# Context keys and values prepared in pieces between the steps of the first two attentions; x loaded first; one score buffer; unread matmuls

## The chip, the cores and the metric

The kernel runs on one core of one Trainium2 chip. The metric is device time in microseconds (us) of one execution. Three executions of the kernel before took 651.27, 659.06 and 651.32 us; their median is 651.32 us.

## What is computed

Eight sequences of 64 tokens with 256 features (x), and for each a context of 1601 rows of 256 features, go through two layers:

```
x = x + L0_xattn(layernorm(x), ctx, ctx)   # causal: only the first 64 context rows count
x = x + L0_attn(layernorm(x))              # keys and values through a 64-wide latent
x = x + L0_ffn(layernorm(x))               # 32 experts, top 4, and a shared one
x = x + L1_xattn(layernorm(x), ctx)        # 16 query heads, one key and value head of 16, all 1601 rows
x = x + L1_attn(layernorm(x))              # causal attention with a layer norm behind it
x = x + L1_ffn(layernorm(x))               # 8 experts of width 1024, the best one per token
```

`L1_xattn` multiplies each context by `Wkv` (256 x 32), which gives 16 key and 16 value columns per context row. This product does not depend on x, so it can be made at any time ahead of `L1_xattn`. The kernel keeps the keys as three bf16 parts in six groups of columns (`ctx_kT`), and the values in float32 (`ctx_v`).

## The kernel before

Each engine runs one program, written out by hand in order; semaphores tie the programs together. An engine that waits holds up everything behind it in its program. All 512 tokens are one tile: 128 partitions by 4 groups. In the names, `0x`, `0a` and `1a` are the attentions `L0_xattn`, `L0_attn` and `L1_attn`; `m0` and `m1` are the two expert stages; `mq` is `L1_xattn`.

**The first stretch.** SyncE (SP) loads the constants and then the eight contexts through a ring of three buffers (L286 to L290): a context is loaded when the projection three places ahead is done. The weights of the later stages (`wall`, from column 4 D, L291) and the zeroing of a scratch tensor stand behind the last context on the same queue. ScalarE (ACT) issues x, the 64 context rows, biases and the first weights (L466 to L472).

Per context b the work is: `kv_project` (TensorE, L1014), a copy to SBUF on ACT (L474), `kv_turn` (four transposes, L1025), a copy on ACT (L481), the split into bf16 parts on VectorE (DVE, L686) and the doubling of parts on GpSimd (POOL, L374), `keys_turn` (13 transposes, L1034), and a copy of the turned keys by ACT (L490) and DVE (L698). Eight contexts are pipelined over three of these steps in one loop (L1172). The front of `0x` (layer norm, queries, keys, values) is a Python generator whose four steps are put in rounds 1 to 4 of that loop, with two PSUM banks (6 and 7) for it. The back of `0x` follows when all eight contexts are done (L1186 to L1189).

**An attention.** `attn_front` (L1057) turns the normalised x, then multiplies queries, keys, values. `attn_back` (L1103) goes over four groups of 128 tokens in six rounds: round i has `scores(i)`, `turn_probs(i - 1)` and `values(i - 2)`. Scores of group t lie in PSUM banks 0 and 1 or 2 and 3 by turns, so the scores of two groups can be there at once. DVE takes a maximum and a difference (L762, L765), ACT an exponential (L534), TensorE transposes (L1132), ACT and DVE copy half each (L540, L772), TensorE multiplies by the values (L1142), DVE normalises (L777, L778). At the end y is turned (L1159) and multiplied by the output weights (L1163), and DVE adds x.

**Layer norm.** DVE makes mean and variance (L707, L710), POOL the root (L389, L390), DVE the scaled rows (L718). TensorE then turns them (`turn_x`, L1045).

## Time and profile before

| what | us |
|---|---|
| median of the three runs shown | 651.32 |
| the profiled execution | 657.39 |
| its span, first to last instruction | 655.2 |

The mean granted TensorE clock of that execution is 0.886 of full speed (1.2 GHz is half, 2.4 GHz full). All stretches below are read from this one profiled execution; times are from the start of its span. The rows on which the prediction rests are gathered behind the diff.

### The profile page before, as it was taken

Reading aid. Unit: us, or ns where it says so; the run is one execution under the profiler, and the core shown is the slowest. Engines: PE = TensorE matmul, PEld = TensorE weight load, DVE = VectorE, ACT = ScalarE, POOL = GpSimd, SP = SyncE. Lnnn points to the kernel's source line nnn. Section 1 sums busy time; section 2 is a strip of 40 time slices with the busy share of each in tenths; the row PEclk is TensorE's granted clock in tenths of the full one; section 3 lists DMA queues with packets and bytes.
Section 4 is the critical chain, followed back from the end, with each engine's and each line's share of the span. In section 5 each row is a group of like instructions: output and inputs, shape, how many; then the busy total and the mean of one; then the engine's idle time right before and its main releaser. Section 6 shows DMA issues by size and latency. Waiting matters only on the chain.

```text
span 655.2 us, 14637 instructions
## 1 busy us (share of the span) xinstructions
PE 513.8 (78%) x6254; PEld 357.8 (55%) x6254; DVE 344.9 (53%) x688; ACT 286.6 (44%) x467; POOL 98.2 (15%) x160
## 2 busy tenths in 40 slices
PE   1399585774599999967999999999597530999991
PEld 0146363353266666543576677666355430899991
DVE  0354554564556666655799899985447452011111
ACT  0157220431356566524787787878233010223320
POOL 3222102000033334324000000000300002000002
PEclk9799787997889999976999999999889755799997
DMA  8958000001145555380000000000510002478902
GB/s 334 370 201 321 4 2 0 0 2 48 54 111 144 162 146 151 104 295 26 3 4 3 3 3 4 3 3 4 216 45 3 0 0 66 144 267 292 308 32 88
DMA packets 35039, 64.98 MB, mean 99 GB/s; under 512 B 3264, under 2 KB 24640, under 8 KB 34592
## 3 DMA queue, kind: packets, MB, share of 16 engines
q1 hardware_dynamic: 31424, 58.64, 26.9%
q10 hardware_dynamic: 3168, 4.37, 2.0%
q8 instruction: 49, 0.80, 0.5%
q0 software_dynamic: 384, 1.05, 0.5%
q14 instruction: 14, 0.11, 0.1%
HBM read 60.05 MB, written 4.00 MB: 98 GB/s over the span
## 4 chain that ended last, share of the span: by engine, by line
PE 58%; issue 16%; DVE 13%; ACT 4%; POOL 3%; another core or an unknown queue 3%; DMA 1%; ACTq 1%; POOLq 0%; DVEq 0%
PE ps L1208 8%; PE ps L1054 8%; PE ps L1314 8%; PE ps L1282 7%; PE ps L1230 6%; PE ps L1328 6%; PE ps L1142 2%; PE ps L1021 2%; PE ps L1132 2%; DVE region L765 1%; DVE ln_stats L707 1%; PE ps L1120 1%; DVE region L762 1%; PE ps L1096 1%
## 5 line engine op out<-in xcount | busy, mean ns | idle before, releaser
L906 DVE TENSOR_REDUCE region<-ps 128x1 f32<-128x512 f32 x192 | 124.2, 688 | 21.2 <-PE ps L1282 21.1
L646 ACT ACTIVATE region<-ps 128x1024 f32<-128x1024 f32 (+1 forms) x112 | 105.9, 963 | 20.2 <-PE ps L1314 19.7
L1282 PE MATMUL ps<-ctx_kT,region 96*32 96x512 bf16 x768 | 83.2, 391 | 2.0 <-DVE region L906 1.6
L1314 PE MATMUL ps<-region,ctx_kT 98*32 98x512 bf16 x832 | 73.7, 388 | 1.1 <-ACT region L624 1.1
L1328 PE MATMUL ps<-region,ctx_v 128*32 128x128 f32 (+1 forms) x1664 | 70.6, 273 | 0.0
L1208 PE MATMUL ps<-region 128*128 128x512 f16 x264 | 65.6, 395 | 0.1
L1328 PEld LDWEIGHTS ps<-region,ctx_v 128*32 128x32 f32 (+1 forms) x1664 | 57.0, 110 | 9.8 <-issue 0.8
L675 ACT ACTIVATE region<-ps,ctx_v 128x128 f32<-128x128 f32 x88 | 25.1, 368 | 75.8 <-PE ps L1054 75.8
L1230 PE MATMUL ps<-region 128*128 128x256 bf16 x396 | 49.9, 277 | 8.2 <-DVE region L858 8.2
L421 POOL TENSOR_TENSOR region<-region 128x512 f32<-128x512 f32 x33 | 38.1, 1155 | 82.7 <-ACT region L589 81.2
L1230 PEld LDWEIGHTS ps<-region 128*128 128x128 bf16 x396 | 39.1, 99 | 20.6 <-DVE region L858 9.3
L1208 PEld LDWEIGHTS ps<-region 128*128 128x128 bf16 x264 | 26.4, 101 | 27.6 <-issue 4.9
L866 DVE SCALAR_TENSOR_TENSOR region<-ps,region 128x512 f32<-128x512 f32 x33 | 22.8, 692 | 35.1 <-PE ps L1208 32.8
L1049 PE MATMUL ps<-const_f,xn 128*128 128x128 f32 x40 | 9.8, 426 | 37.3 <-DVE xn L718 37.3
L1282 PEld LDWEIGHTS ps<-ctx_kT,region 96*32 96x32 bf16 x768 | 23.5, 95 | 28.1 <-DVE region L906 16.9
L1054 PE MATMUL ps<-region 128*128 128x128 f32 x288 | 36.6, 289 | 1.0 <-DVE region L993 1.0
L1054 PEld LDWEIGHTS ps<-region 128*128 128x128 f32 x288 | 36.2, 205 | 2.0 <-DVE region L993 1.7
L1021 PE MATMUL ps<-region,context_kv_weights 128*32 128x512 f32 (+1 forms) x128 | 18.8, 615 | 17.0 <-DMA region<-in_ctxT 17.0
L993 DVE COPY region<-ps 128x256 f32<-128x256 f32 x11 | 4.7, 425 | 50.2 <-PE ps L1412 50.2
L574 ACT ACTIVATE region<-region 128x512 bf16<-128x512 f32 x33 | 20.8, 630 | 21.1 <-POOL region L421 21.1
L589 ACT ACTIVATE region<-region 128x512 bf16<-128x512 f32 x33 | 20.8, 630 | 21.0 <-DVE region L876 21.0
L1314 PEld LDWEIGHTS ps<-region,ctx_kT 98*32 98x32 bf16 x832 | 25.0, 97 | 8.4 <-ACT region L624 1.7
(215 smaller groups left out, 765.7 us busy)
## 6 DMA issues: line engine op xcount, KB each, us to landing
region<-in_w SPq DMA_DIRECT2D x15, 1024.0 KB, 8.3
region<-in_ctxT SPq DMA_DIRECT2D x8, 1601.0 KB, 9.6
region<-gates SPq DMA_DIRECT2D x32, 256.0 KB, 3.5
ctx_kT<-in_w SPq DMA_DIRECT2D x7, 1024.0 KB, 7.5
region<-in_moe SPq DMA_DIRECT2D x33, 192.0 KB, 2.4
attn_weights<-in_wall SPq DMA_DIRECT2D x1, 2152.0 KB, 14.5
slots_x<-zeros SPq DMA_DIRECT2D x1, 1408.0 KB, 17.7
attn_weights<-in_wall ACTq DMA_DIRECT2D x1, 1024.0 KB, 16.1
```

What stands on the lines that cost most here:

```text
L421: pool.tensor_tensor(hr[n % 2], t2[n % 2], hp[n % 4][0], ALU.subtract).then_inc(m0["r"], 1)
L646: act.activation(probs[u % NP_][:, 0:512 * n_keys], ps[:, pr:pr + n_keys, :].rearrange("p b n -> p (b n)"), ACT.Exp).then_inc(mq["exp"], 1)
L675: ins = act.activation(hT[j % 2][:, k, :], ps[:, (1, 6)[j % 2] + hh, (k % 4) * P:(k % 4 + 1) * P], ACT.Gelu, bias=b1_s[:, j, k:k + 1])
L866: ins = dve.scalar_tensor_tensor(out=dst, in0=bank(2 + n % 2), scalar=1.0 / XS, in1=sa[n % 2], op0=ALU.mult, op1=ALU.mult)
L906: ins = dve.tensor_reduce(mp[g % 2][:, j // 3, j % 3:j % 3 + 1], bank(4 + n % 2), AX.X, ALU.max)
L1021: ins = pe.matmul(ps[32 * g:32 * g + 32, b % 2, 0:n], wkv_sb[:, c, :], ctx_ring[b % 3][:, c, 512 * g:512 * g + n], start=(c == 0), stop=(c ...
L1054: ins = pe.matmul(dst, lhs(c), rhs(c), start=(c == 0), stop=(c == C - 1))
L1208: ins = pe.matmul(bank(dst), wn[:, c * 256 + half * 128:c * 256 + half * 128 + 128], xp[k][:, c, :], start=(c == 0 and k == 0), stop=(c == ...
L1230: ins = pe.matmul(ps[:, 6 + t // 2, (t % 2) * D:(t % 2) * D + D], hp[n % 4][k][:, t * P:(t + 1) * P], w0[n % 4][:, 512:768], start=(n == 0 ...
L1282: ins = pe.matmul(ps[32 * i:32 * i + 32, at, :], QT[0:KQ, b, h + i // 2, 32 * (i % 2):32 * (i % 2) + 32], kT[0:KQ, b, 512 * c:512 * c + 51 ...
L1314: ins = pe.matmul(ps[32 * c:32 * c + 32, 2 * (u % 2) + i, :], kT[0:KQ2, b, k * P + 32 * c:k * P + 32 * c + 32], QT[0:KQ2, b, 8 * r:8 * r + ...
L1328: ins = pe.matmul(ps[32 * c:32 * c + 32, 7, 0:P], v_ctx[0:rows_, b, k, :], probs[u % NP_][0:rows_, 512 * i + P * c:512 * i + P * (c + 1)], ...
```

## The change

The contexts are no longer prepared in a loop of their own. `0x` starts at once, and a table `CONTEXT` says behind which step of `0x` or `0a` TensorE and ACT do which piece (project, turn, keys) of which context. POOL makes the whole split of a context, which DVE shared before. All eight contexts are through at the end of `0a`.

In PSUM the contexts use banks 0 (projected and turned) and 1 and 2 (keys); `0x` and `0a` have one buffer of two banks for scores and one for the product with the values (`depth` 1). `1a` keeps its banks and two buffers.

x is the first load of SP's queue; the first weights are second on ACT's queue. Waits are finer: `x_in`, `src_in`, `wall_in` in place of one wait for all.

`keep_clock(n, at)` issues n matmuls of 128x512 bf16 into a PSUM bank that nobody reads. It stands in twelve places, mostly ahead of a wait of TensorE: 9, 6, 21, 22 and 60 ahead of the turn of the normalised x in `0x`, `0a`, `m0`, `1a` and `m1`; 12 and 22 in `m0`; 14, 7 and 2 in `mq`; 6 in a round of `1a`; 45 in `m1` ahead of the wait for the slots. That is 226 in all.

The core of the diff:

```diff
+        BANKS = {"0x": dict(xt=3, lat=7, q=5, k=3, v=(7, 5), sc=(3,), pt=5, vo=(7,), yt=3, out=(5, 6, 7, 3)),
+                 "1a": dict(xt=0, q=2, k=4, v=(6, 7), sc=(0, 2), pt=4, vo=(6, 7), yt=0, out=(2, 3, 4, 5))}
+        BANKS["0a"] = BANKS["0x"]
+        CONTEXT = {("0x", 2): [("project", 0)], ("0x", 3): [("turn", 0), ("project", 1)], ("0x", 4): [("keys", 0)],
+                   ("0x", 5): [("turn", 1), ("project", 2)], ("0x", 6): [("keys", 1)], ("0x", 7): [("turn", 2), ("project", 3)],
+                   ("0x", 8): [("keys", 2)], ("0x", 9): [("turn", 3)], ("0x", 10): [("keys", 3), ("project", 4)],
+                   ("0x", 11): [("turn", 4), ("project", 5)], ("0a", 1): [("keys", 4), ("turn", 5)], ("0a", 2): [("project", 6)],
+                   ("0a", 3): [("keys", 5)], ("0a", 4): [("turn", 6)], ("0a", 5): [("project", 7)], ("0a", 6): [("keys", 6)],
+                   ("0a", 7): [("turn", 7)], ("0a", 9): [("keys", 7)]}
...
         def _(sp):
-            sp.dma_start(wkv_sb[:], a["wkv"].rearrange("(c p) n -> p c n", p=P)).then_inc(wkv_in, 16)
+            sp.dma_start(x[:], a["x"].rearrange("(t p) n -> p t n", p=P)).then_inc(x_in, 16)
             sp.dma_start(cf[:], a["cf"]).then_inc(const_in, 16)
             sp.dma_start(cb[:], a["cb"]).then_inc(const_in, 16)
+            sp.dma_start(wkv_sb[:], a["wkv"].rearrange("(c p) n -> p c n", p=P)).then_inc(wkv_in, 16)
...
             def context_tile(b):
                 pool.wait_ge(kv["raw"], b + 1)
+                if b >= 2:
+                    pool.wait_ge(kv["keys_ps"], b - 1)
+                lk(pool.tensor_copy(k6[:, :, 0], kf))
+                lk(pool.tensor_tensor(k_r1, kf, k6[:, :, 0], ALU.subtract))
+                lk(pool.tensor_copy(k6[:, :, 1], k_r1))
+                pool.tensor_tensor(k6[:, :, 3], k_r1, k6[:, :, 1], ALU.subtract)
                 pool.tensor_copy(k6[:, :, 2], k6[:, :, 0])
                 pool.tensor_copy(k6[:, :, 4], k6[:, :, 0])
-                pool.tensor_copy(k6[:, :, 5], k6[:, :, 1]).then_inc(kv["dup"], 3)
+                pool.tensor_copy(k6[:, :, 5], k6[:, :, 1])
+                pool.tensor_copy(v_ctx[:, b, :, 0:16], kvs[b % 2][:, :, 16:32]).then_inc(kv["dup"], 1)
...
+            root()
+            pool.wait_ge(misc_in, 16 * 3)
+            add_bias("0x")
+            for b in range(4):
                 context_tile(b)
+            root()
+            context_tile(4)
+            add_bias("0a")
+            for b in range(5, NB):
+                context_tile(b)
...
-            act.dma_start(x[:], a["x"].rearrange("(t p) n -> p t n", p=P)).then_inc(misc_in, 16)
-            act.dma_start(srcT[:], a["ctx64T"].rearrange("(c p) n -> p c n", p=P)).then_inc(misc_in, 16)
-            act.dma_start(bcol[:], a["bcol"]).then_inc(misc_in, 16)
+            act.dma_start(bcol[:], a["bcol"]).then_inc(wall_in, 16)
+            act.dma_start(wall[:, :, 0:4 * D], wall_d[:, :, 0:4 * D]).then_inc(wall_in, 16)
+            act.dma_start(srcT[:], a["ctx64T"].rearrange("(c p) n -> p c n", p=P)).then_inc(src_in, 16)
...
             def keys_turned(b):
                 act.wait_ge(kv["keys_ps"], b + 1)
-                act.activation(kT[0:KQ2, b, 0:1024], ps[0:KQ2, 4, :].bitcast(BF16), ACT.Copy).then_inc(kv["keys_lo"], 1)
+                act.activation(kT[0:KQ2, b, :], ps[0:KQ2, 1:3, :].rearrange("p b n -> p (b n)").bitcast(BF16)[:, 0:SP], ACT.Copy).then_inc(kv["keys"], 1)
...
         def _(pe):
+            def keep_clock(n, at):
+                for _ in range(n):
+                    pe.matmul(bank(at), ident_b, mask_b, start=True, stop=True, skip_group_check=True)
             def kv_project(b):
                 pe.wait_ge(ctx_in[b % 3], 16 * (b // 3 + 1))
-                if b >= 2:
-                    pe.wait_ge(kv["turn_sb"], 2 * (b - 1))
+                if b >= 1:
+                    pe.wait_ge(kv["raw"], b)
...
+            def turn_x(s, at, n_keep, keep_at):
+                keep_clock(n_keep, keep_at)
                 pe.wait_ge(s["ln"], base(s, "ln") + TT)
...
                 def scores(t):
-                    b0 = 2 * (t % 2)
-                    if t >= 2:
-                        pe.wait_ge(s["z"], base(s, "z") + t - 1)
+                    b0, depth = at["sc"][t % len(at["sc"])], len(at["sc"])
+                    if t >= depth:
+                        pe.wait_ge(s["z"], base(s, "z") + t - depth + 1)
...
             def attn(n):
+                for i, _ in enumerate(attn_steps(n)):
+                    context(n, i)
-            front = attn_front("0x")
-            for i in range(NB + 2):
...
+            attn("0x")
             pe.wait_ge(wall_late_in, 16)
             attn("0a")
-            turn_x(m0)
+            turn_x(m0, 5, 21, 4)
+            keep_clock(12, 4)
             pe.wait_ge(m0["x_lo"], 1)
...
+                if n == 2:
+                    keep_clock(22, 6)
                 if n >= 2:
                     down(n - 2)
...
+            keep_clock(14, 5)
             pe.wait_ge(mq["ln"], 1)
...
+            keep_clock(7, 7)
             rows(0)
+            keep_clock(2, 7)
             scores(0)
...
-            turn_x(m1)
+            turn_x(m1, 0, 60, 6)
...
+            keep_clock(45, 5)
             pe.wait_ge(m1["slot"], 2)
```

`attn_steps` is `attn_front` and `attn_back` joined, with a step behind: 0 the turn of x, 1 queries, 2 keys, 3 values, 4 to 9 the six rounds, 10 the turn of y, 11 the output. ACT's program has the same pieces at the same steps, behind ACT's own work of the step.

## Rows read from the trace of the kernel before

**Rows 1.** Chain that ended last, at two stage ends: start, duration, what.
```profile
105.45 1.42 DVE ln_stats L707 x4
153.49 1.42 DVE ln_stats L707 x4
```

**Rows 2.** Timeline, TensorE behind the layer norm of 0a: start, duration, operation, idle before.
```profile
110.28 1.94 PE L1049 MATMUL ps<-const_f,xn 128*128 128x128 f32 x8 [5.32 <-DVE xn L718]
```

**Rows 3.** Timeline, pieces of the context work.
```profile
14.33 3.64 PE L1021 MATMUL ps<-region,context_kv_weights 128*32 128x512 f32 x16 [14.33 <-DMA region<-in_ctxT]
...
56.40 0.89 PE L1042 MATMUL ps<-const_bf,region 128*98 128x128 bf16 x13
57.22 1.92 PE L1021 MATMUL ps<-region,context_kv_weights 128*32 128x512 f32 x16
...
59.07 0.58 PE L1031 MATMUL ps<-const_f,region 128*128 128x128 f32 x4
...
61.20 1.02 ACT L492 ACTIVATE ctx_kT<-ps 98x1024 bf16<-98x1024 bf16 x1 [0.52 <-PE ps L1042]
```

**Rows 4.** DMA issues: out<-in, queue, count, KB, us from issue to landing.
```profile
attn_weights<-in_wall SPq DMA_DIRECT2D x1, 2152.0 KB, 14.5
...
const_bf<-in_cb SPq DMA_DIRECT2D x1, 224.0 KB, 5.8
```

**Rows 5.** Timeline, products of an attention's front (0x twice, then 0a).
```profile
37.25 3.65 PE L1054 MATMUL ps<-xnT,attn_weights 128*128 128x512 f32 x8
...
50.49 3.71 PE L1096 MATMUL ps<-attn_weights,ctx64T 128*64 128x128 f32 x64
...
113.24 7.37 PE L1054 MATMUL ps<-xnT,attn_weights 128*64 128x512 f32 x12 [1.02 <-DVE xnT L729]
```

**Rows 6.** Timeline, one group of tokens through the rounds of 1a.
```profile
488.01 0.60 PE L1114 MATMUL ps<-const_bf 128*128 128x512 bf16 x2
488.55 1.09 PE L1120 MATMUL ps<-region 64*64 64x256 f32 x16
...
490.97 1.22 DVE L765 TENSOR_TENSOR region<-ps,region 128x1024 f32<-128x1024 f32 x1
492.23 1.06 ACT L534 ACTIVATE region<-region 128x1024 f32<-128x1024 f32 x1 [3.87 <-DVE region L765]
...
495.70 0.60 ACT L540 ACTIVATE region<-ps 128x512 f32<-128x512 f32 x1
...
496.44 1.06 PE L1132 MATMUL ps<-const_f,region 128*128 128x128 f32 x8 [0.55 <-ACT region L540]
497.44 1.13 PE L1142 MATMUL ps<-region 128*64 128x34 f32 x32
```

**Rows 7.** POOL: one subtraction (timeline); a line's duration, ns min/median/max.
```profile
293.53 0.67 POOL L430 TENSOR_TENSOR region<-region 128x256 f32<-128x256 f32 x1 [4.70 <-ACT region L603]
...
L379 POOL COPY region<-region x8: 355/361/724, 26.8 to 68.1; 128x208 bf16<-128x208 bf16 x8
```

**Rows 8.** Windows: stretch, its length, busy us (count) by engine, clock, DMA, GB/s.
```profile
168.00:169.00 1.00, 1.00 (x6) 0.47 (x5) 0.90 (x4) 0.00 (x0) 0.00 (x0) 0.89 0.00 0
...
506.00:507.00 1.00, 1.00 (x28) 1.00 (x25) 0.41 (x2) 0.09 (x1) 0.00 (x0) 0.57 0.00 0
```

**Rows 9.** Timeline, TensorE behind idle stretches in m0, mq, 1a, m1.
```profile
180.24 2.74 PE L1230 MATMUL ps<-region 128*128 128x256 bf16 x12 [6.16 <-DVE region L858]
...
187.05 1.89 PE L1208 MATMUL ps<-region 128*128 128x512 f16 x8
...
475.84 8.60 PE L1054 MATMUL ps<-xnT,attn_weights 128*128 128x512 f32 x16 [1.08 <-DVE xnT L729]
...
531.66 1.97 PE L1049 MATMUL ps<-const_f,xn 128*128 128x128 f32 x8 [13.79 <-DVE xn L718]
...
534.41 3.58 PE L1054 MATMUL ps<-attn_weights,xnT 128*128 128x8 f32 x16 [0.78 <-DVE xnT L729]
...
558.25 6.64 PE L1054 MATMUL ps<-region 128*128 128x128 f32 x32 [0.52 <-DVE region L993]
```

More of the change, by code:

```diff
@@ L232, in build @@
         pool_chain = [sem("pool_chain"), 0]
-        kv = sems("kv", "proj turn_sb turned raw split dup keys_ps keys_lo keys_hi vals")
+        kv = sems("kv", "proj turn_sb turned raw dup keys_ps keys")
         ATT = "ln xt_ps xt bk q_ps k_ps v_ps lat_ps lat qe ke ve v0 xb sc z ex pt_ps pt pv y yt_ps yt o_ps x"
@@ L514, in attn_front @@
                 act.wait_ge(s["bk"], base(s, "bk") + 1)
+                if n == "0x":
+                    act.wait_ge(const_in, 32)
                 for v in range(4):
-                    act.activation(k_Tm[:, 1, v, :], bank((f or 4) + 1), ACT.Identity, bias=bkm[:, 1, v:v + 1],
+                    act.activation(k_Tm[:, 1, v, :], bank(at["k"] + 1), ACT.Identity, bias=bkm[:, 1, v:v + 1],
                                    scale=vmask[:, v:v + 1]).then_inc(s["ke"], 1)
@@ L798, in after_stage @@
                 dve.wait_ge(s["x"], base(s, "x") + TT)
[L800 to L819 removed]
+            attn("0x")
             after_stage(st["0x"])
@@ L1026, in kv_turn, with context @@
                 pe.wait_ge(kv["turn_sb"], 2 * (b + 1))
[L1027 to L1028 removed]
                 for u in range(4):
                     r = P if u == 0 else 96
[L1031 removed]
+                    ins = pe.transpose(ps[:, 0, u * P:u * P + r], kvT_sb[b % 2][0:r, u * P:(u + 1) * P], ident[0:r, 0:r])
                 ins.then_inc(kv["turned"], 1)
             def keys_turn(b):
[L1035 to L1036 removed]
+                pe.wait_ge(kv["dup"], b + 1)
                 if b >= 1:
[L1038 to L1039 removed]
+                    pe.wait_ge(kv["keys"], b)
                 for t in range(KT_N):
[L1041 removed]
+                    at = ps[0:KQ2, 1 + t // 8, :].bitcast(BF16)[:, (t % 8) * P:(t % 8 + 1) * P]
                     ins = pe.transpose(at, Ks[b % 2][:, t, 0:KQ2], ident_b)
                 ins.then_inc(kv["keys_ps"], 1)
[L1045 removed]
+            def context(n, i):
+                for what, b in CONTEXT.get((n, i), ()):
+                    if what == "project":
+                        kv_project(b)
+                    elif what == "turn":
+                        kv_turn(b)
+                    else:
+                        keys_turn(b)
+            def turn_x(s, at, n_keep, keep_at):
+                keep_clock(n_keep, keep_at)
                 pe.wait_ge(s["ln"], base(s, "ln") + TT)
@@ L1199, in _ @@
             ins.then_inc(m0["log_ps"], 1)
+            pe.wait_ge(kv["keys"], NB)
             def up(n):
```

291 lines of the change are left out of this document (113 added, 178 removed).

## Prediction

> **What bounds the kernel now.** I read the chain of waits first. It gives the ends of the first two attentions: the layer norm behind `0x` starts at 105.45 us, the one behind `0a` at 153.49 [rows 1]. So everything up to the end of `0a` takes 153.5 us, and `0a` alone 48.0. Next I read the timeline of TensorE. The contexts' products run in a loop of their own ahead of the back of `0x`; one context is a projection of 1.92 us, a turn of 0.58 and a turn of the keys of 0.89 [rows 3], 3.4 us of TensorE. The two attentions, by contrast, are chains across engines: in a round, DVE works 1.22 us twice, then ACT 1.06 for the exponential, and TensorE only 1.06 and 1.13 for transposes and values [rows 6]. TensorE has holes there. Last I read the granted clock by the microsecond. Behind idle stretches it stands at 1.2 GHz, and the matmuls right behind take up to twice their time: 3.64 us for the first projection against 1.92 later [rows 3], 6.64 us for the first 32 products of `m1` [rows 9].
>
> **The change, part by part.** I walk along the new order with durations of these rows, at the full clock unless said.
>
> *Front of `0x`.* The constants took 5.8 us from issue to landing [rows 4]; they are issued within the first 2 us and now have the 512 KB of x ahead of them on SP's queue: I take 8.5 us. The layer norm is done by then or soon after (5.3 us from x, with the last addition [rows 2]). Nine unread matmuls at the low clock cost 4.2 us (eight of 512 columns take 1.89 at the full clock [rows 9], so 0.47 each at half). Turn 1.94, copy 0.6: 15.3. Queries and keys 3.65 each, projection 1.92, values 3.71, turn and copy 1.4, projection 1.92, first scores 1.65 (0.60 and 1.09, overlapping) [rows 3, 5, 6]: the first scores stand at 33.2. The first weights have 10 KB ahead of them on ACT's queue and are not late here; they cost nothing, since the contexts behind them are not needed before.
>
> *Rounds of `0x`.* With one score buffer, TensorE may write scores t + 1 only when DVE has made both passes, 2.5 us. The new wait in a projection (`raw`, since bank 0 now holds both projected and turned data) is the costlier one: ACT copies the turned data only behind the exponential and a copy of its own round, and the next scores are queued on TensorE behind that projection. So rounds with a projection cost 2.5 + 1.06 + 0.6 + 0.7 + 1.92 + 1.65 = 8.4, the others 4.2 and 4.7 (1.06 + 1.13 + 0.89 + 1.65) [rows 3, 6]: 4.2, 8.4, 4.7, 6.8 (no scores), then 4.8 for what is left: 62.1. Now POOL is late: it makes the whole split, eight operations. Its nearest rows are a subtraction of 256 elements, 0.67 us, and a copy of 208, 0.36 [rows 7]; two and six of these with the handshakes give 3.7. The keys of context 3 thus wait 0.7 + 3.7 = 4.4, and the output of `0x` is queued behind them and a projection: 0.89 + 1.92 + 4.0 + 0.4 (16 products half as wide as the 8 of 3.65 us [rows 5], and an addition): x is ready at **73.4**, 32 us earlier.
>
> *`0a`.* Its weights are the second late thing. SP issues them behind the last context, and that is released by the fifth projection, at 69.3. They took 14.5 us from issue to landing [rows 4], so 84.4, while xn is there at 78.2. What excludes a worse case is that the same two transfers and the same zeroing behind them ran in this row; in the best case they cost nothing. I take the row. Behind them: six unread at the low clock 2.8, turn 1.94, copy 0.7, twelve products 6.4 (7.37 at the low clock, 5.5 by the 3.65 for eight [rows 5]), keys and turn 1.5, keys of `0a` 1.3, projection 1.9, values 1.9, keys 0.9, scores 1.1: 104.8. Rounds by the same rule: 3.6, 4.1, 4.2, 5.2, 3.5, then keys 0.9, and the turn of y with ACT's copy of the keys in front of its own (1664 columns, 1.6 by the 1.02 for 1024 [rows 3]) 3.7, output 4.7: **134.7**. Against 153.5 that is **-18.8 us**. DVE loses four splitting operations and a copy for each context; nothing waits for it there, so I cost that at nothing. POOL's bias addition and the earlier clearing of `v_sm` are hidden by the same waits.
>
> *Unread matmuls.* In `m0` the turn goes from 1.94 to 1.06 (eight transposes at the full clock [rows 6]), the first `down` from 2.74 to 1.4 and the `up` behind it loses some 1.2 [rows 9]: -3.5. In `1a` the turn -0.9 and 8.60 to 7.3 (twice 3.65): -2.2. In `m1` the turn -0.9, 3.58 to 1.8: -2.7. Sixty at 0.22 to 0.24 fit into the hole of 13.8 us [rows 9]. The 45 end several microseconds before the blocks arrive, so of the 6.64 I count half the possible gain, -1.5. For `mq` and the 6 in `1a` I count nothing; the idle time of TensorE there covers them, and if it does not, they cost 0.24 each. Sum **-9.9**; bounds 0 and -14. That the clock is raised at all is shown by dense matmuls of 512 columns: it stood at 0.89 in the fifth microsecond of such a stretch and at full behind [rows 8].
>
> Together -28.7: the profiled execution's 657.39 would become 628.7. The median of the runs shown is 651.32, 6 us below that execution; I take the same terms off it: **622 us**.
>
> **Rules of the skill against it.** In 506 to 507 us TensorE was busy all the time, with 28 short matmuls, and the clock fell to 0.57 [rows 8]: being busy with small work does not hold it. If short and transposing matmuls decide over the clock in the attentions, the sum is the fourth rival's 648, and 622 if the projections do. The Trainium skill (TensorE: Matmul & The Clock Gate, Part 4) says that transposes do not count as busy for the clock, which speaks for 648. A POOL copy took 724 ns once against 361 as a rule [rows 7]; at that pace throughout, the sum is the third rival's 633. The Trainium skill (SBUF — State Buffer, Who interferes with whom) says that VectorE and GpSimd share one pair of ports and lock each other out, which speaks against moving the split to POOL while DVE works.
>
> **Rivals.**
> 1. *The unread matmuls give nothing* (the clock falls again before the real work, as it may behind the 45): 651.3 - 18.8 = 632. For it: the waits behind some of them outlast them. Against: the 60 and the 21 end close to the turn.
> 2. *The late weights are not late*, since less else is on the queues, and `mq` gains too: 622 - 6.2 - 2 = 614.
> 3. *POOL is twice as slow*, 7.4 us per context; three of the eight have no slack (0, 3 and 7): +11, 633.
> 4. *The low clock holds through both attentions.* Projection +1.7, turn and keys +1.5 per context, 26 us for eight: the front gives +7, the rest -9.9: 648, no change. For it: the 0.57 above. Against: TensorE does eight dense projections more there.
> 5. *Slower: the unread matmuls run at the low clock.* At 0.47 each, 60 take 28 us in a hole of 13.8, 14 too many; at the bare doubling of 0.22, 12. In proportion, the 166 outside the front and the 45 cost 33: 651.3 - 18.8 + 33 = 666. It decides from about 0.35 us each, where the overrun eats the front's gain. Against: the rise seen in rows 8.
>
> **How the numbers follow.** Forecast 50%, rivals 18, 14, 5, 9 and 4%. A measurement of this kernel tells changes beyond 2% (13 us) from none: faster is below 638.3, slower above 664.3. The forecast's own range is 612 to 634; the late transfers and POOL's unknown pace carry it. Rival 2 reaches down to 606; rival 1 with the same spread reaches up to 640; outside lie rivals 4 and 5 and some edges. Faster 0.82 (forecast, 2, most of 1 and 3), within 2% 0.13, slower 0.05.
>
> **What would show it.** The layer norm behind `0x` starts near 73 us and that behind `0a` near 135. TensorE waits some 6 us for `attn_weights` ahead of `0a`, and some 4 us for POOL ahead of the keys of contexts 3 and 7. Rounds with a projection last 8 us, others 4 to 5. The granted clock is full at the turns of `m0`, `1a` and `m1`; the turns take about 1.06 us. The forecast is wrong if the second layer norm comes later than 145, if the turns still take 1.9 us, or if the 60 end behind the layer norm.

## The result and the profile after

The changed kernel takes **625.97 us** (median of ten executions, 622.29 to 629.12), the kernel before 652.56 in the same series. The ratio is **0.957, 95% interval 0.953 to 0.960**. 622 was predicted, with a range of 606 to 640. The profiled execution of after took 624.85 us (span 622.9, mean granted clock 0.954); against the 657.39 us of the profile before this is 32.5 less, where the medians differ by 26.6. Why these two differ is told below.

First the layer norms behind `0x` and behind `0a`, in the timeline of VectorE (start, duration, operation); they answer to [rows 1]:

```profile
77.68 1.41 DVE L709 BATCH_NORM_STATS2 ln_stats<-x 128x6 f32<-128x256 f32 x4
...
134.26 1.41 DVE L709 BATCH_NORM_STATS2 ln_stats<-x 128x6 f32<-128x256 f32 x4
```

105.45 became 77.68 (73.4 predicted) and 153.49 became 134.26 (134.7 predicted). The second number came out although the first did not, so two errors in between cancel. Now TensorE in `0x` and at the head of `0a`, to be held against [rows 3, 4] (in brackets the idle time before, and what ended it):

```profile
40.53 3.64 PE L1008 MATMUL ps<-region,context_kv_weights 128*32 128x512 f32 x16 [3.36 <-ACT region L509]
...
55.91 2.99 PE L1008 MATMUL ps<-region,context_kv_weights 128*32 128x512 f32 x16 [2.09 <-ACT region L509]
...
68.17 1.62 PE L1025 MATMUL ps<-const_bf,region 128*98 128x128 bf16 x13 [2.68 <-POOL ctx_v L402]
69.72 3.64 PE L1008 MATMUL ps<-region,context_kv_weights 128*32 128x512 f32 x16
...
86.68 2.74 PE L996 MATMUL ps<-const_bf 128*128 128x512 bf16 x6 [6.46 <-DMA attn_weights<-in_wall]
89.22 1.79 PE L1042 MATMUL ps<-const_f,xn 128*128 128x128 f32 x8
```

The waits are those of the prediction: ACT's copy ahead of the projections (`raw`), POOL ahead of the keys of context 3, and 6.46 us for the late weights. The durations are not: three of the projections take 3 to 3.6 us where 1.92 was counted. The windows say why (stretch, length, busy us of PE, PEld, DVE, ACT and POOL, then the granted clock, DMA share, GB/s):

```profile
38.00:39.00 1.00, 0.00 (x0) 0.00 (x0) 0.94 (x2) 0.62 (x1) 0.00 (x0) 1.00 0.00 0
39.00:40.00 1.00, 0.00 (x0) 0.00 (x0) 0.00 (x0) 1.00 (x3) 0.00 (x0) 0.78 0.00 0
40.00:41.00 1.00, 0.47 (x6) 0.43 (x10) 0.00 (x0) 0.39 (x2) 0.47 (x2) 0.50 0.00 0
```

The clock fell to its lower level (0.50) within the wait of 3.36 us, and the projection behind it paid.

Behind the front, in `mq`, `1a` and `m1` (timeline of TensorE; two lines of VectorE and one of POOL stand among those of `1a`):

```profile
263.78 1.13 PE L1047 MATMUL ps<-attn_weights,xnT 128*128 128x256 f32 x4 [0.47 <-ACT xnT L611]
...
279.29 1.05 PE L1298 MATMUL ps<-region,ctx_kT 98*32 98x512 bf16 x16
...
445.93 2.54 DVE L744 TENSOR_SCALAR region<-const_f,bias_columns 128x4 f32<-128x4 f32 x2
...
446.09 2.35 POOL L418 TENSOR_TENSOR x_plus_bias<-xn,bias_rows 128x1024 f32<-128x1024 f32 x1 [1.50 <-DVE xn L720]
...
448.38 0.68 DVE L731 COPY xnT<-ps 128x512 f32<-128x512 f32 x1
...
449.11 8.83 PE L1047 MATMUL ps<-xnT,attn_weights 128*128 128x512 f32 x16 [1.95 <-DVE xnT L731]
...
483.79 3.72 PE L1047 MATMUL ps<-attn_weights,yT 128*128 128x256 f32 x16 [0.92 <-ACT yT L574]
...
503.17 3.07 PE L1047 MATMUL ps<-attn_weights,xnT 128*128 128x8 f32 x16 [0.78 <-DVE xnT L731]
...
526.68 5.92 PE L1047 MATMUL ps<-region 128*128 128x128 f32 x32 [0.52 <-DVE region L974]
```

The same two in the timeline of before:

```profile
285.41 2.08 PE L1054 MATMUL ps<-attn_weights,xnT 128*128 128x256 f32 x4 [0.47 <-ACT xnT L592]
...
302.91 1.90 PE L1314 MATMUL ps<-region,ctx_kT 98*32 98x512 bf16 x16 [0.68 <-ACT region L624]
```

The queries of `mq` take 1.13 us and not 2.08, the first scores 1.05 and not 1.90. But the 16 products of `1a`, which I had put at 7.3, still take 8.83 (8.60 in [rows 9]): the unread matmuls ahead of the turn end in time, but VectorE is held up behind POOL, TensorE idles 1.95 us, and the clock falls. The kernel before has the same pair of instructions (2.54 us of VectorE at 472.66 beside 2.35 of POOL at 472.82), so this wait could have been read there.

By stage, from the starts of the layer norms' first instructions in each profile (us; "rest" runs from the norm behind `1a` to the end of the span; the kernels from the fourth row on come below):

| kernel | to end of `0x` | `0a` | `m0` | `mq` | `1a` | rest | median of runs |
|---|---|---|---|---|---|---|---|
| before | 105.45 | 48.04 | 127.45 | 186.47 | 50.95 | 136.84 | 652.56 |
| before, second profile | 102.71 | 46.35 | 126.82 | 186.14 | 51.23 | 136.35 | 651.64 |
| after | 77.68 | 56.58 | 125.30 | 181.11 | 47.33 | 134.90 | 625.97 |
| no_unread | 77.63 | 56.53 | 127.94 | 185.89 | 51.26 | 136.55 | 637.69 |
| early_wall | 74.21 | 51.17 | 125.50 | 182.44 | 50.90 | 133.88 | 620.59 |
| fill_waits | 71.72 | 57.83 | 124.15 | 182.40 | 50.88 | 133.72 | 621.85 |
| rear_small | 74.65 | 56.13 | 124.48 | 182.36 | 49.65 | 132.33 | 620.85 |
| tail_1a | 74.80 | 56.49 | 124.45 | 182.58 | 47.09 | 133.99 | 621.71 |
| pool_twice | 86.03 | 72.03 | 124.65 | 182.58 | 51.01 | 133.90 | 649.81 |
| contexts_first | 114.72 | 54.82 | 125.04 | 182.48 | 50.90 | 133.74 | 667.97 |
| contexts_first_held | 117.90 | 46.03 | 124.54 | 182.57 | 50.92 | 133.74 | 656.10 |
| combined | 66.72 | 49.24 | 123.58 | 182.83 | 45.91 | 131.02 | 603.92 |
| combined2 | 66.44 | 54.15 | 124.31 | 183.00 | 44.22 | 131.08 | 604.62 |
| combined3 | 66.97 | 49.23 | 123.89 | 182.34 | 44.66 | 133.31 | 601.40 |

Such a table also shows what one profile is worth. Stages with the same code differ, as far as their timelines show, by the clock: `rear_small` and `tail_1a` have the front of after unchanged and reach the end of `0x` 3 us sooner; `1a` takes 50.9 to 51.0 in five kernels that leave it as it is in after, and 47.3 in the profile of after.

### The profile page after: what moved, and what is told of

It reads as the page before. It is cut to its first block, busy times and chain, and to the rows that moved or that the text cites. A ratio compares the mean times of both kernels' runs of the same rounds, so it can differ in the third digit from the quotient of the medians.

```text
span 622.9 us, 15065 instructions
## 1 busy us (share of the span) xinstructions
PE 541.8 (87%) x6480; PEld 363.5 (58%) x6480; DVE 326.9 (52%) x648; ACT 290.3 (47%) x467; POOL 111.6 (18%) x192
## 3 DMA queue, kind: packets, MB, share of 16 engines
q0 software_dynamic: 384, 1.05, 0.5%
## 4 chain that ended last, share of the span: by engine, by line
PE 54%; issue 17%; DVE 11%; another core or an unknown queue 7%; DMA 5%; POOL 2%; ACT 2%; SPq 0%; POOLq 0%; ACTq 0%; DVEq 0%
PE ps L1189 8%; PE ps L1298 8%; PE ps L1266 7%; PE ps L1047 7%; PE ps L1211 6%; PE ps L1312 6%; PE ps L996 2%; DMA attn_weights<-in_wall 2%; PE ps L1092 1%; DVE region L887 1%; DVE region L765 1%; DVE region L762 1%; DMA region<-in_moe 1%; DMA const_bf<-in_cb 1%
## 5 line engine op out<-in xcount | busy, mean ns | idle before, releaser
L665 ACT ACTIVATE region<-ps 128x1024 f32<-128x1024 f32 (+1 forms) x112 | 105.9, 963 | 19.7 <-PE ps L1298 19.2
L996 PE MATMUL ps<-const_bf 128*128 128x512 bf16 x226 | 56.6, 410 | 15.0 <-DMA const_bf<-in_cb 8.5
L1189 PE MATMUL ps<-region 128*128 128x512 f16 x264 | 63.8, 386 | 0.9 <-DMA region<-in_moe 0.8
L1211 PE MATMUL ps<-region 128*128 128x256 bf16 x396 | 48.6, 273 | 2.1 <-DVE region L839 2.1
L996 PEld LDWEIGHTS ps<-const_bf 128*128 128x128 bf16 x226 | 23.0, 104 | 45.1 <-DMA const_bf<-in_cb 8.5
## 6 DMA issues: line engine op xcount, KB each, us to landing
attn_weights<-in_wall SPq DMA_DIRECT2D x1, 2152.0 KB, 12.8
```

What stands on the lines that cost most here:

```text
L665: act.activation(probs[u % NP_][:, 0:512 * n_keys], ps[:, pr:pr + n_keys, :].rearrange("p b n -> p (b n)"), ACT.Exp).then_inc(mq["exp"], 1)
L996: pe.matmul(bank(at), ident_b, mask_b, start=True, stop=True, skip_group_check=True)
L1189: ins = pe.matmul(bank(dst), wn[:, c * 256 + half * 128:c * 256 + half * 128 + 128], xp[k][:, c, :], start=(c == 0 and k == 0), stop=(c == ...
L1211: ins = pe.matmul(ps[:, 6 + t // 2, (t % 2) * D:(t % 2) * D + D], hp[n % 4][k][:, t * P:(t + 1) * P], w0[n % 4][:, 512:768], start=(n == 0 ...
```

## Experiments

### What the unread matmuls give: no_unread

```diff
             def keep_clock(n, at):
-                for _ in range(n):
+                for _ in range(0):
```

> The changed kernel with none of the 226 unread matmuls; the reordered front and the loads stay. My theory: the front's gain and the clock's gain are separate and add. Against the changed kernel the stages lose what they gained: m0 2.2 us, mq 5.4, 1a 3.6, m1 1.9, and some 3 us at the head of 0x (its turn 1.9 in place of 1.04, its first eight products beginning at the low clock). Sum 16: about 642 us, and LN behind 0a near 138 us. Rival (the unread matmuls give nothing by themselves, the stage differences come from elsewhere, the reordering or the execution): within 3 us of 626. Third: without them the low clock also spreads through both attentions, LN behind 0a later than 142 and 650 or more.

Measured: **637.69 us, ratio to before 0.978 [0.973, 0.982]**, 11.7 above after. The sum in the expectation was 16; the missing part is the head of `0x`: without the nine, the first scores come 2.6 us later, but the norm behind `0x` at 77.63, as in the profile of after, whose own low clock cost it 3 us. The six ahead of the turn of `0a` give nothing: they begin only when the weights are there, take 2.74 us, and `0a` is as long without them (56.53). Behind the front the stages lose 2.6, 4.8, 3.9 and 1.7 against the profile of after, 13.0 together. Against the other kernels that hold these stages unchanged, `1a` loses only 0.4. So reordering and loads work by themselves and give some 15 us (652.96 in this series to 637.69); the unread matmuls add some 12 to them. What they would give in the kernel before was not run.

### Late weights: early_wall

```diff
             for b in range(NB):
+                if b == 5:
+                    sp.dma_start(wall[:, :, 4 * D:W_TOTAL], ...).then_inc(wall_late_in, 16)
                 if b >= 3:
                     sp.wait_ge(kv["proj"], b - 2)
...
-            sp.dma_start(wall[:, :, 4 * D:W_TOTAL], ...).then_inc(wall_late_in, 16)
```

> The changed kernel with the load of the late weights issued ahead of context 5 and not behind context 7. My theory: the wait of 6.46 us ahead of 0a goes; the turn of 0a starts when xn is there, near 83.2 us and not at 89.22, at the full clock; LN behind 0a comes 6 us earlier, near 128, and the whole takes about 620. Rival: the split on POOL (contexts 4 and 5) or the two last contexts, loaded later, take the wait over: LN behind 0a at 132 or later, the whole within 2 us of 626.

Measured: **620.59 us, 0.951 [0.946, 0.956]**, 5.4 below after. The head of `0a`, timeline of TensorE:

```profile
76.91 1.24 PE L997 MATMUL ps<-const_bf 128*128 128x512 bf16 x5 [0.16 <-issue]
79.76 1.09 PE L1043 MATMUL ps<-const_f,xn 128*128 128x128 f32 x8 [1.61 <-DVE xn L721]
```

The turn now waits for xn alone and runs at the full clock. Stage `0a` goes from 56.1 to 56.6 in its siblings to 51.17. Nothing took the wait over: the weights had been late only because they stood behind a context that could not be loaded yet.

### Holes of `0x`: fill_waits

```diff
+            FILL = {("project", 2): (8, 1), ("project", 3): (7, 2), ("keys", 3): (6, 3)}
             def context(n, i):
                 for what, b in CONTEXT.get((n, i), ()):
+                    if (what, b) in FILL:
+                        pe.wait_ge(kv["keys"], FILL[what, b][1])
+                        keep_clock(FILL[what, b][0], 1)
```

> The changed kernel with 21 more unread matmuls in 0x: 8 ahead of the projection of context 2, 7 ahead of that of context 3, 6 ahead of the keys of context 3, each behind a wait for ACT's copy of earlier keys (the bank they write). My theory: the projections behind these waits take 3.64, 2.99 and 3.64 us because the clock fell in the idle 2 to 3 us before them; with the holes filled they take 1.92 each, the keys of context 3 0.93 and not 1.62, the scores behind project(2) 1.65 and not 2.7. LN behind 0x comes 4 to 6 us earlier, near 73 (my prediction's 73.4). But the late weights are then still released by project(4): they land some 5 us earlier too, and LN behind 0a moves as much, to 129 or 130; the whole about 621. Rival: the clock stays low whatever stands in the holes (short bursts of unread work do not hold it), projections still 3 us or more, the unread ones overrun by 1 to 2 us each, and the whole takes 627 to 630.

Measured: **621.85 us, 0.953 [0.948, 0.958]**. Timeline of TensorE:

```profile
41.57 1.92 PE L1008 MATMUL ps<-region,context_kv_weights 128*32 128x512 f32 x16 [1.63 <-ACT region L509]
...
54.19 1.92 PE L1008 MATMUL ps<-region,context_kv_weights 128*32 128x512 f32 x16 [0.58 <-ACT region L509]
...
64.80 0.93 PE L1025 MATMUL ps<-const_bf,region 128*98 128x128 bf16 x13 [1.39 <-POOL ctx_v L402]
65.66 1.92 PE L1008 MATMUL ps<-region,context_kv_weights 128*32 128x512 f32 x16
...
81.12 2.34 PE L996 MATMUL ps<-const_bf 128*128 128x512 bf16 x5 [6.86 <-DMA attn_weights<-in_wall]
```

Every projection takes 1.92 us, and the norm behind `0x` starts at 71.72, 1.7 before the predicted 73.4. The rounds start at 31.19, 35.20, 43.42 and 48.04, 4.0, 8.2 and 4.6 us apart, where 4.2, 8.4 and 4.7 were walked; POOL holds the keys of context 3 up for 2.7 us (62.12 to 64.80, filled here in part) and not 4.4. This settles the first miss: the order was walked rightly, the durations were those of the wrong clock. The weights landed 3 us earlier than in `rear_small` (81.12 against 84.12), and the wait for them stayed 6.9 us. Of the 3 us some 1.2 to 1.7 are left at the end of `0a` (129.55 against 130.78 and 131.29), where the turn ran at the low clock behind that wait; against the profile of after itself it is 4.7. The median is 4.1 lower, in between.

### Three small edits behind the front: rear_small

```diff
-                    keep_clock(22, 6)
+                    keep_clock(16, 6)
-            keep_clock(45, 5)
+            keep_clock(62, 5)
+                if n == "1a":
+                    ... the two products for bkm (L744)
                 normalise(x, xn, s["ln"])
```

> Three independent edits behind the first two attentions, each read in its own stage. (1) 1a: DVE makes the masked key biases (two products of 4 columns, 2.54 us beside POOL's addition of 2.35) ahead of the layer norm and not behind it. If POOL's addition only held up these two, DVE's copy of the turned x starts at about 447.2 and not 448.38, TensorE's idle before the products falls from 1.95 to 0.8 us, and they run at the full clock: stage 1a some 2.5 us shorter. If POOL holds up any DVE work, the copy itself ends no earlier, and the stage is the same or 0.2 longer. (2) m0: 16 and not 22 ahead of the first down product: 1.1 us shorter if the overrun was all, nothing if the wait for the data takes over. (3) m1: 62 and not 45 ahead of the first blocks: the first 32 products take 3.9 and not 5.92 us, 2 us shorter; 0 if the time is set by the loads. Sum by my theory 5.5: 620.5 us.

Measured: **620.85 us, 0.950 [0.945, 0.956]**. In `1a`, timeline:

```profile
437.35 1.97 DVE L741 TENSOR_SCALAR region<-const_f,bias_columns 128x4 f32<-128x4 f32 x2
437.37 1.91 POOL L463 MEMSET region<- 128x2176 f32 x1 [17.66 <-DVE x L921]
...
444.63 7.13 PE L1052 MATMUL ps<-xnT,attn_weights 128*128 128x512 f32 x16 [0.79 <-DVE xnT L731]
...
480.13 6.65 PE L1052 MATMUL ps<-attn_weights,yT 128*128 128x256 f32 x16 [0.78 <-ACT yT L574]
```

(1) held: idle 0.79 and not 1.95, products 7.13 and not 8.83. Part was given back: the two products now collide with POOL's clearing (1.97 us where the first pair of the kernel takes 0.35), and the layer norm takes 0.3 longer; and the end of the stage fell to the low clock, which is not the edit's doing (next experiment). (2) gave nothing that can be told: `m0` takes 124.48 with 16 and 124.15 and 124.45 with 22 in two other kernels. (3) gave some 1.5: the rest takes 132.33 against 133.7 to 134.0. In the stages the three come to 2.8 us, half of the 5.1 by which the median is lower; so that the total met the 620.5 expected is in part luck.

### The end of `1a`: tail_1a

```diff
+                    if i == TT and n == "1a":
+                        keep_clock(8, 0)
                     if 1 <= i <= TT:
                         turn_probs(i - 1)
...
+                if n == "1a":
+                    keep_clock(3, 2)
                 pe.wait_ge(s["y"], base(s, "y") + TT)
...
+                if n == "1a":
+                    keep_clock(3, 2)
                 pe.wait_ge(s["yt"], base(s, "yt") + 2)
...
+            keep_clock(3, 6)
             pe.wait_ge(m1["xt"], 2)
```

> The changed kernel with 17 more unread matmuls: in 1a 8 ahead of the turn of the last probabilities (TensorE waits 2.1 us there), 3 ahead of the turn of y, 3 ahead of the output products; 3 between turn and logits of m1. In the profile of the changed kernel the last stretch of 1a ran at the full clock (turn of y 1.09, output 3.72 us), in three other executions of the same code at half (1.97, 5.8 to 6.65). My theory: the wait of 2.1 us is at the edge of what the clock survives, so it goes one way or the other from run to run; with the holes filled it survives always. Stage 1a 47 us and not 51, logits 1.8 and not 3.07; the whole about 621 to 622.5. Rival: the clock in this stretch is set by something else: output still at 5.8, the whole 626 or more.

Measured: **621.71 us, 0.954 [0.944, 0.965]**. Timeline of TensorE:

```profile
475.30 1.06 PE L1125 MATMUL ps<-const_f,region 128*128 128x128 f32 x8 [0.28 <-ACT region L570]
...
481.19 3.72 PE L1047 MATMUL ps<-attn_weights,yT 128*128 128x256 f32 x16 [0.27 <-ACT yT L574]
...
500.57 1.95 PE L1047 MATMUL ps<-attn_weights,xnT 128*128 128x8 f32 x16
```

Stage `1a` 47.09. What the profile of after showed once by luck (47.33) is had here by filling the hole. Five other kernels with the same `1a` took 50.9 to 51.0, so most executions of after probably do not have it, and the -3.6 of its profile in `1a` is not what the median gained. The logits take 1.95 us, but they do so in those five kernels too, which leave the wait ahead of them unfilled; for them the filling is not shown to matter.

### POOL's pace: pool_twice

```diff
                 pool.tensor_copy(k6[:, :, 5], k6[:, :, 1])
+                ... the seven operations of the split once more
                 pool.tensor_copy(v_ctx[:, b, :, 0:16], ...).then_inc(kv["dup"], 1)
```

> The changed kernel with POOL's seven operations of the key split made twice for each context (the same values again), so that a context takes POOL some 6.4 us in place of 3.3. It tells what POOL's pace is worth, which my third rival put at 11 us for twice the time. My theory: only the keys of contexts 3 and 7 wait for POOL, and the late weights move with the first of these: LN behind 0x 3 us later, LN behind 0a 6 us later, the whole about 632. Rival: every context waits once the slack of the rounds (about 2 us) is used up, +2 to 3 for each of the six others too: LN behind 0a 12 us later or more, 638 or more. Third: the late weights' wait covers it, within 2 us of 626.

Measured: **649.81 us, 0.994 [0.989, 0.999]**, 24 above after; the rival. Timeline of TensorE:

```profile
35.39 0.93 PE L1032 MATMUL ps<-const_bf,region 128*98 128x128 bf16 x13 [3.77 <-POOL ctx_v L409]
...
36.83 1.98 PE L1118 MATMUL ps<-region 64*64 64x256 f32 x16
...
65.20 1.62 PE L1032 MATMUL ps<-const_bf,region 128*98 128x128 bf16 x13 [3.26 <-POOL ctx_v L409]
...
77.58 1.62 PE L1032 MATMUL ps<-const_bf,region 128*98 128x128 bf16 x13 [6.12 <-POOL ctx_v L409]
...
118.41 1.62 PE L1032 MATMUL ps<-const_bf,region 128*98 128x128 bf16 x13 [3.45 <-POOL ctx_v L409]
...
147.41 1.62 PE L1032 MATMUL ps<-const_bf,region 128*98 128x128 bf16 x13 [3.57 <-POOL ctx_v L409]
```

A context's split takes POOL 7.28 us (28.06 to 35.34) and not 3.34 (28.00 to 31.34 in after): 3.0 are the seven operations (two of 0.59, five of 0.36), the rest waits between operations, which the edit puts behind each of them. That is the pace of the prediction's third rival. Five contexts now wait for POOL: 0, 2, 3, 5 and 7, in the lines above, 17.5 us more than in after, where only context 3 waits (2.68). Contexts 1 and 6 wait 0.16 and 0.26 us, context 4 not at all. What is left of the 24 fits the clock that falls in these waits (keys 1.62 and not 0.93, scores 1.98 and not 1.09). So the split on POOL has hardly any slack in five contexts, and more than 3 us in the other three.

### The places of the pieces: contexts_first, contexts_first_held

```diff
-        CONTEXT = {("0x", 2): [("project", 0)], ("0x", 3): [("turn", 0), ("project", 1)], ...
+        CONTEXT = {("0x", 0): [("project", 0), ("turn", 0), ("project", 1), ("keys", 0), ("turn", 1), ...
```

> The changed kernel with all pieces of all eight contexts in one row behind the turn of x in 0x (POOL's splits ahead of its bias additions), as the kernel before had them ahead of the attentions; x first, one score buffer, the finer waits and the unread matmuls stay. It tells what the placing between the steps is worth by itself. By bank 0 alone a context takes 1.92 (project) + 0.86 + 0.58 + 0.68 and handshakes, 4.8 us; eight take 39. My theory: the pieces in their present places lie in large part in TensorE's idle time, so the row costs more than they do now: LN behind 0x near 95, behind 0a near 140, the whole 630 or more. Rival A (the pieces lengthen each round as much as they take in a row, the front's gain came from x first and the finer waits): LN behind 0a at 134 or earlier, the whole 626 or less. Rival B (the loads of contexts, some 4.3 us each, set the row's pace and all comes late): LN behind 0a at 150 or later, 640 or more.

Measured: **667.97 us, 1.026 [1.016, 1.036]**. Timeline of TensorE in the row and in `0a`:

```profile
57.28 0.93 PE L1020 MATMUL ps<-const_bf,region 128*98 128x128 bf16 x13 [1.39 <-POOL ctx_v L400]
...
60.41 1.92 PE L1003 MATMUL ps<-region,context_kv_weights 128*32 128x512 f32 x16 [1.84 <-ACT region L504]
63.71 0.93 PE L1020 MATMUL ps<-const_bf,region 128*98 128x128 bf16 x13 [1.38 <-POOL ctx_v L400]
...
138.58 1.99 PE L1106 MATMUL ps<-region 64*64 64x256 f32 x16 [2.59 <-DVE region L760]
...
163.20 5.84 PE L1042 MATMUL ps<-attn_weights,yT 128*128 128x256 f32 x16 [0.78 <-ACT yT L569]
```

A context takes 6.4 us in the row (57.28 to 63.71), not the 4.8 I had put: the next turn stands behind keys that wait for POOL. The loads did not set the pace: behind the first context TensorE waits for none. So my theory's direction held and its size did not, and of rival B the number came true without its cause. The surprise is `0a`: 54.8 us with no piece of a context in it, hardly less than the 56.6 of after with four contexts and a wait of 6.46. The next kernel tells clock from chain.

```diff
+                HELD = {1: 9, 2: 3, 4: 8} if n != "1a" else {}
                 for i in range(TT + 2):
+                    if i in HELD:
+                        pe.wait_ge(kv["keys"], NB)
+                        keep_clock(HELD[i], 0)
...
-                turn_x(s, at["xt"], *{"0x": (9, 7), "0a": (6, 4), "1a": (22, 7)}[n])
+                turn_x(s, at["xt"], *{"0x": (9, 7), "0a": (22, 4), "1a": (22, 7)}[n])
... and 3 each ahead of the turn of y and of the output
```

> The kernel with all pieces of the contexts in one row, and with unread matmuls in the waits of TensorE inside 0x and 0a: 9, 3 and 8 ahead of rounds 1, 2 and 4, 3 and 3 ahead of the turn of y and of the output, 22 and not 6 ahead of the turn of x in 0a. With the pieces in one row 0a took 54.8 us without any piece in it, at a mean granted clock of 0.72. My theory: that was the low clock alone (turns of 1.97, scores of 1.99, products of 7.52 and 5.84 us), which the pieces hold up when they stand in the holes. With unread matmuls there instead, 0a takes 45 to 47 us, 0x from its queries on 40 and not 43, and the whole comes from 668 to about 656. So the pieces' places would be worth some 30 us by hiding and some 10 by the clock. Rival: 0a is bound by the chain across DVE and ACT whatever the clock: 53 or more, the whole at 666 or more.

Measured: **656.10 us, 1.007 [1.003, 1.010]**, as my theory had it, and so is `0a`; but `0x` from its queries on took 42.7 us and not 40, against 43.2 without. Windows over the whole of `0a`, first without, then with the unread matmuls:

```profile
114.70:169.50 54.80, 40.53 (x311) 26.26 (x310) 26.98 (x45) 14.27 (x20) 3.61 (x3) 0.72 0.00 1
```

```profile
117.90:163.90 46.00, 38.18 (x349) 23.00 (x352) 26.99 (x45) 14.17 (x20) 3.62 (x3) 1.00 0.00 1
```

At the full clock `0a` takes 46.0 without any context and 49.2 with four (`combined3`, below): a context between the steps costs some 0.8 us there, and 6.4 in this row. The places of the pieces are worth 42 us against this row; 12 of these come back with the unread matmuls, 8.8 of them in `0a` by the two profiles, by the clock that otherwise the pieces' own work keeps up in the holes. A row in a better order would cost less; none was run. Nor did a run part the loads, the finer waits and the single score buffer from the places, so their shares of the front's gain stay open.

### A second profile of before: before_again

The same kernel, no edit.

> The kernel before once more, unchanged, for a second profile of it: the first was of an execution of 657.39 us, 4 to 5 above the median. My theory: executions of it differ in how long the low clock lasts behind each wait of TensorE. So a profile of about 652 us has the same stages and shows its 5 us in stretches where the granted clock is below full (0a, the entries of mq and 1a), and the front's gain, -19.2 by the two profiles, is smaller by some of that. Rival: the difference lies in loads, in the loop over contexts, and the layer norm behind 0x moves from 105.45 by 3 us or more.

Measured: **651.64 us, 1.000 [0.995, 1.004]**, span 649.6. The two layer norms of [rows 1], timeline of VectorE:

```profile
102.71 1.41 DVE L707 BATCH_NORM_STATS2 ln_stats<-x 128x6 f32<-128x256 f32 x4
...
149.06 1.40 DVE L707 BATCH_NORM_STATS2 ln_stats<-x 128x6 f32<-128x256 f32 x4
```

Behind the front the two profiles agree within 0.7 us a stage. 4.4 of the 5.6 us between them lie ahead of the end of `0a`, 2.7 of them ahead of the end of `0x`. The last values of `0x` in the timeline of TensorE, in the first profile and then in the second:

```profile
92.48 3.15 PE L1142 MATMUL ps<-region 128*64 128x34 f32 x64
```

```profile
93.61 2.06 PE L1142 MATMUL ps<-region 128*64 128x34 f32 x64
```

Up to here the second is 1.1 us behind, so the loads and the loop gave it nothing. Behind the same wait of 1.51 us its values, turn of y and output run at the full clock, in the first at the low one (output 3.72 and 5.8 us). The other 1.7 stand in the output of `0a` (3.72 and 5.4). So it is the clock, as my theory had it, and the rival is out although the norm behind `0x` moved by almost its 3 us. The front that I subtracted from was 4.4 us longer than that of an execution near the median.

### All of it: combined, combined2, combined3

```diff
-                   ("0x", 8): [("keys", 2)], ("0x", 9): [("turn", 3)], ("0x", 10): [("keys", 3), ("project", 4)],
-                   ("0x", 11): [("turn", 4), ("project", 5)], ("0a", 1): ...
+                   ("0x", 8): [("keys", 2)], ("0x", 9): [("turn", 3)], ("0x", 11): [("keys", 3), ("project", 4), ("turn", 4)],
+                   ("0a", 0): [("project", 5)], ("0a", 1): ...
-                   ("0a", 7): [("turn", 7)], ("0a", 9): [("keys", 7)]}
+                   ("0a", 7): [("turn", 7)], ("0a", 11): [("keys", 7)]}
... and the edits of early_wall, fill_waits (without the 6), rear_small and tail_1a; 7 in the first round of 0a, 3 and not 6 ahead of its turn
```

> All of it together: the late weights ahead of context 5; unread matmuls in the holes ahead of projections 2 and 3, in the first round of 0a and at the end of 1a and ahead of the logits; the keys of context 3 and the projection of context 4 behind the output products of 0x and not ahead of them, the projection of context 5 behind the turn of 0a, the keys of context 7 behind the output of 0a; the key biases of 1a ahead of its layer norm; 16 and 62 in m0 and m1. If what holds the path is what the traces show (a 6.5 us wait for weights, 2.7 for POOL ahead of the output, 1.8 for ACT's copy of keys ahead of the output of 0a, and projections at half clock), LN behind 0x comes near 68, behind 0a near 115, and with 3 us each behind in 1a and m1 the whole takes about 606. Rival: the moved pieces come back as waits in 0a (its turn, its products), LN behind 0a at 122 or later, 613 or more.

Measured: **603.92 us, 0.928 [0.919, 0.937]**; the norm behind `0x` at 66.72, behind `0a` at 115.96. The moved pieces did not come back as waits. But in `1a` (timeline) the products took 8.83 again:

```profile
427.51 1.09 PE L1059 MATMUL ps<-const_f,xn 128*128 128x128 f32 x8 [1.17 <-DVE xn L721]
...
427.54 2.35 POOL L419 TENSOR_TENSOR x_plus_bias<-xn,bias_rows 128x1024 f32<-128x1024 f32 x1 [1.50 <-DVE xn L721]
...
428.64 0.69 DVE L732 COPY xnT<-ps 128x512 f32<-128x512 f32 x1 [1.19 <-PE ps L1059]
...
429.39 8.83 PE L1064 MATMUL ps<-xnT,attn_weights 128*128 128x512 f32 x16 [0.78 <-DVE xnT L732]
```

`combined2` has `"1a": (27, 7)` and `keep_clock(3, 7)` behind that turn.

> The combined kernel (603.9 us) with 27 and not 22 unread matmuls ahead of the turn of x in 1a and 3 more between that turn and the products. In the combined kernel the 16 products took 8.83 us, since the clock fell behind two waits of 1.17 and 0.78 us; in the run with the small edits they took 7.13. My theory: with both filled they take 7.13 each time, stage 1a 44.5 us and not 45.91, the whole 602 to 603. Rival: the 27 end behind xn and delay the turn by what they win, the same time within 1 us.

Measured: 604.62 us, 0.928 [0.919, 0.936]: the same. `1a` did shrink to 44.22, but in this profile the clock fell at the end of `0a` (54.15 in place of 49.24), timeline:

```profile
104.48 1.71 PE L1144 MATMUL ps<-const_f,region 128*128 128x128 f32 x8 [1.55 <-ACT region L571]
...
114.44 5.65 PE L1064 MATMUL ps<-attn_weights,yT 128*128 128x256 f32 x16 [0.78 <-ACT yT L575]
```

`combined3` fills that end too: `keep_clock(6, 1)` ahead of the last turn of probabilities in `0a`, and 3 and 3 as in `tail_1a`.

> The last combined kernel with 12 more unread matmuls at the end of 0a: 6 ahead of the turn of the last probabilities, 3 ahead of the turn of y, 3 ahead of the output products. In two profiles of kernels with the same end of 0a, the clock stayed full there once (stage 49.24 us, output 3.72) and fell once behind a wait of 1.55 us (54.15, output 5.65), as it did at the end of 1a. My theory: filled, it stays full always, and the median loses what falls in some executions: stage 0a 49 us, the whole 601 to 602, with a narrower spread than 600 to 607. Rival: what looks like a coin in 0a comes from the work ahead of it and not from this wait: 604 and the same spread.

Measured: **601.40 us (600.70 to 602.38), 0.920 [0.917, 0.923]**: 8.0% below before and 3.8% below after by the ratios (0.920 / 0.957); `0a` took 49.23.

## Why the prediction was right, and where not

- **End of `0x`: 73.4 predicted, 77.68 measured.** The step that failed is "projection 1.92" in the rounds with a projection: durations "at the full clock unless said", though the walk itself put a wait ahead of each. Three projections at the low clock, with the scores and keys behind them, are 3 to 6 us (`fill_waits`). POOL's wait was smaller, 2.68 and not 4.4, and the keys of context 7, named beside those of context 3, did not wait at all (126.31, right behind the values). The written terms add to 73.7 and not 73.4.
- **Late weights: 6.2 predicted, 6.46 measured**, on the path (`early_wall`, 5.4 us). Rival 2 is out.
- **End of `0a`: 134.7 predicted, 134.26 measured.** The weights were released 4.5 us later than walked (73.83 in the chain of waits, 69.3 predicted), but landed in 12.8 us and not 14.5; the twelve products took 5.56 and not 6.4; from the first maximum (106.05) to the norm it was 28.2 and not 29.9. This made good for `0x` by luck: the right sum hides mis-sized terms of both signs. (69.3 and 14.5 give 83.8; the 84.4 in the prediction has 0.6 without a term.)
- **Front -18.8**: -19.2 by the profiles used, but -14.8 by the second profile of before. With the two other profiles of the front of after (130.78 and 131.29) in its place it is some 18. The step that failed is "I take the same terms off" the median: the profile of before was 6 us above it, and 4.4 of these lay in the stretch that the change shortens, where its clock had fallen.
- **Unread matmuls -9.9**: about 12 by `no_unread`, some 3 of them in the front, where none was counted, and 9 to 10.5 behind it (against `early_wall`, `fill_waits` and `pool_twice`, which leave those stages as they are). That the sum came out is in part luck, as its parts did not. `mq`, put at 0 because idle time covers its 23, gains 3.3 to 5.4 us: they do cost nothing, but the clock they leave behind serves the stage's first products and scores, a term that the prediction put at nothing. The turns of `m0`, `1a` and `m1` take 1.09 or 1.10 us, as forecast, but the 1.3 for `1a`'s products did not come (8.83), and of the 1.8 for the logits 0.5 came in this profile (3.07 us; 1.95 in five later ones). `m0` gained 2.2 of 3.5 and the first blocks of `m1` 0.7 of 1.5. Rivals 1 and 5 are out.
- **Rival 3, POOL at twice the time: +11** was mis-sized by half; `pool_twice` measured +24 at that pace. "Three of the eight have no slack" failed: contexts 2 and 5 have none either, and each wait also costs clock.
- **Rival 4, the low clock through both attentions**, had the right mechanism. It was held off by the pieces of the contexts between the steps: without them `0a` ran at 0.72. Its "against" named the projections; that it is they, and not the turns or keys, is not shown.

Of the two rules that the prediction weighed against the change, neither decided it. The row that rival 4 was read from, 0.57 with 28 short matmuls in 506 to 507, does not show that small work lets the clock fall: TensorE had waited 2.11 us until 504.39, and in the second profile of before 42 of the same matmuls ran at 1.00 in 503 to 504, behind a wait of 1.55. Two products of 4 columns between SBUF operands took VectorE 2.54 us beside POOL's addition in `1a`, and a copy out of PSUM 0.69, its usual time, beside the same addition (`combined`, 428.64). The split on POOL slowed the scaling in the layer norm of `0a` to 2.19 us in after (1.38 in `1a`), hidden under the wait for the weights. The Trainium skill (SBUF — State Buffer, Who interferes with whom) says that VectorE and GpSimd share one port pair, that some VectorE operations between SBUF operands need it, and that then one waits for the whole of the other; the trace agrees. In `combined` the clock fell over waits of 1.17 and 0.78 us with only eight transposes between them; in `rear_small`, with 0.38 in place of 1.17, it held. The Trainium skill (TensorE: Matmul & The Clock Gate, Part 4) says that transposes do not count as busy for the clock in the way that other matmuls do; the two runs agree with that and do not prove it.

## What to carry to other kernels

Work that nobody waits for is best placed where a chain across engines leaves TensorE idle: it pays twice, by its own time and by the clock that it keeps up for the chain. When walking a new order, count the pieces behind a wait at both levels of the clock, or fill the wait: here the clock fell behind waits of 1.5 to 2.1 us in some executions, and behind one of 3.4 in every profile that has it. And read a stage's time from several profiles before subtracting from it; here equal code differed by up to 5 us a stage.

## What was not expected of the hardware

The same wait lets the clock fall in one execution and not in the next: at the end of `1a` a wait of 2.1 us was survived once (output 3.72 us, in after) and cost 2.1 to 2.9 us in the output alone in six other profiles; at the end of `0a` one of 1.55 us did both, and at the end of `0x` in the kernel before one of 1.51. With unread matmuls in the wait, 0.22 to 0.24 us each, the clock held in every profile that has them (output 3.72 in `1a` in four kernels, in `0a` in `combined3`), and the runs went from 600.21 to 607.24 (`combined2`, four executions) to 600.70 to 602.38 (`combined3`, six). That spread alone proves little: `no_unread`, which fills nothing, has 636.90 to 638.64.
